# Graph attention kernel: layer norm and projection two tiles ahead of the neighbour search, the a1/a2 fold moved to TensorE, gathers following the search, and two scatters placed later among the gathers

## What was changed

- x is loaded by a stream of its own, two tiles ahead of the adjacency. The row sums and squares of the layer norm are taken on ScalarE with accumulating activations; VectorE keeps only the reciprocal.
- The fold of a1 and a2 becomes transposes and small matrix products on TensorE with copies on ScalarE, at tile 0. The first adjacency tile arrives in two halves, ahead of the weights.
- In the ring's first round each gather waits for the search only of those tiles whose buffer it overwrites.
- The ranking of the second half (`ranks(1)`) moves from before the main loop to the end of its first iteration, after `exponents(1)`. The scatter of the second half's records moves from after the gathers of tile 1 to after those of tile 4; `indices(1)` moves from iteration 5 to 8, `indices(0)` from tile 30 to 29.
- In the late stage the scatter of pair scores moves from after the gathers of tile 0 to after those of tile 3.

The diff, without the semaphores' declarations and a few lines that only rename a bank or clear a tile:

```diff
         wh_row = [front([ROW]) for u in both]
         dummy = front([ROW])
         a_fold = sb("a_fold", [P, KC, 2 * HEADS])
-        folding = carver(BUFS * SEG * SEGP + 2 * 5 * SEG * 8 + KC * D)
-        a_rows = folding([2, D])
-        fold_tmp = folding([D])
-        stats = [sb(f"stats{u}", [P, 6]) for u in both]
-        mean_var = [sb(f"mean_var{u}", [P, 2]) for u in both]
-        ln_scale = [sb(f"ln_scale{u}", [P, 1]) for u in both]
-        ln_shift = [sb(f"ln_shift{u}", [P, 1]) for u in both]
-        std = [sb(f"std{u}", [P, 1]) for u in both]
+
+        a_col = sb("a_col", [P, 2, KC])
+        a_block = sb("a_block", [P, KC * 2 * HEADS])
+        w0T = x_all[:, TILES - KC:TILES, :]
+        x_sum = [sb(f"x_sum{b}", [P, 1]) for b in bufs]
+        x_sq = [sb(f"x_sq{b}", [P, 1]) for b in bufs]
+        neg_mean = [sb(f"neg_mean{b}", [P, 1]) for b in bufs]
+        ln_scale = [sb(f"ln_scale{b}", [P, 1]) for b in bufs]
+        ln_shift = [sb(f"ln_shift{b}", [P, 1]) for b in bufs]
+        std = [sb(f"std{b}", [P, 1]) for b in bufs]
 
 
         at = [0]
...
         @block.sync
         def _(sp):
             sp.dma_start(pair_sb[:], pairs.rearrange("(p c) two -> p c two", c=PCOL)).then_inc(pair_in, 16)
-            sp.dma_start(w0_sb, w0.rearrange("(k p) n -> p k n", p=P)).then_inc(weights0_in, 16)
-            sp.dma_start(a_rows[:, 0, :], a1.partition_broadcast(P)).then_inc(weights0_in, 16)
-            sp.dma_start(a_rows[:, 1, :], a2.partition_broadcast(P)).then_inc(weights0_in, 16)
-            sp.dma_start(b4_row[:], b4.partition_broadcast(P)).then_inc(weights1_in, 16)
+
+            def load_x(t):
+                if t >= BUFS:
+                    sp.wait_ge(h_made, t - BUFS + 1)
+                if t == TILES - KC:
+                    sp.wait_ge(fold_ready, 1)
+                sp.dma_start(x_all[:, t, :], x_rows[t]).then_inc(x_in[t % BUFS], 16)
 
             def load(t):
                 b = t % BUFS
                 if t >= BUFS:
                     sp.wait_ge(adj_searched, t - BUFS + 1)
-                sp.dma_start(x_all[:, t, :], x_rows[t]).then_inc(x_in[b], 16)
                 sp.dma_start(adj_sb[b][:, :, 0:SEGW], adj_tiles[t]).then_inc(adj_in[b], 16)
 
             def load_records(g):
                 sp.wait_ge(rec_stored[g], 16 * GT)
                 sp.dma_start(rec[:, g * GT:(g + 1) * GT, :], rec_groups[g]).then_inc(rec_in, 16)
 
-            for t in range(TILES):
+            load_x(0)
+            for n, landed in enumerate((adj_first, adj_in[0])):
+                few = slice(n * SEG // 2, (n + 1) * SEG // 2)
+                sp.dma_start(adj_sb[0][:, few, 0:SEGW], adj_tiles[0][:, few, :]).then_inc(landed, 16)
+            load_x(1)
+            sp.dma_start(w0_sb, w0.rearrange("(k p) n -> p k n", p=P)).then_inc(weights0_in, 16)
+            for n, a in enumerate((a2, a1)):
+                sp.dma_start(a_col[:, n, :], a.rearrange("(c p) -> p c", p=P), allow_slow_non_contiguous=True
+                             ).then_inc(weights0_in, 16)
+            load_x(2)
+            for t in range(1, TILES):
                 load(t)
+                if t + 2 < TILES:
+                    load_x(t + 2)
+                if t == 3:
+                    sp.dma_start(b4_row[:], b4.partition_broadcast(P)).then_inc(weights1_in, 16)
                 if t == 2:
                     sp.wait_ge(dummy_made, 3)
                     sp.dma_start(table0_rows[TILES], dummy).then_inc(dummy_stored, 16)
...
                 at, own = RING0[s], caps(s)
                 for k in range(own + 1):
                     column = k if k < own else SLOTS
+
+                    if AFTER0[s] < 0:
+                        pool.wait_ge(adj_searched, TILES - BUFS + 1 + ((at + k + 1) * ROW - 1) // (SEG * SEGP))
                     g.indirect_dma_start(ring[:, at + k, :], None, table0,
                                          bass.IndirectOffsetOnAxis(ap=idx_all[:, s, column:column + 1], axis=0),
                                          bounds_check=N + P - 1, oob_is_err=False).then_inc(gath_in[s % GSEMS], 16)
...
             for u in both:
                 pool.wait_ge(wh_stored[u], 16 * TILES // 2)
             pool.wait_ge(dummy_stored, 16)
-            pool.wait_ge(adj_searched, TILES)
             pool.wait_ge(h_made, TILES)
             for s in range(TILES):
                 gather(s)
-                if s == 1:
+                if s == 4:
+                    pool.wait_ge(adj_searched, TILES)
                     scatter_records(1)
                 if s == 15:
                     pool.wait_ge(hit_idx_ready, 1)
...
 
             for s in range(TILES):
                 gather_late(s)
-                if s == 0:
+                if s == 3:
                     pool.wait_ge(hit_att_ready, 1)
                     pool.wait_ge(score_zeroed, 16 * 8)
                     g.indirect_dma_start(score_dram, bass.IndirectOffsetOnAxis(ap=hit_dst[:, 0:1], axis=0), hit_att[:],
...
                 act.wait_ge(wh_copied, 2 * t + 2)
                 act.dma_start(table0_rows[t], wh_row[u]).then_inc(wh_stored[u], 16)
 
-            def front(t):
-                u = t % 2
-                act.wait_ge(var_ready, t + 1)
-                s.activation(std[u][:], mean_var[u][:, 1:2], ACT.Sqrt, bias=eps_col[:, 0:1]).then_inc(std_ready, 1)
-                if t >= 1:
-                    turn_copy(t - 1)
-                act.wait_ge(ln_ready, t + 1)
+            def spread(t):
+
+                b = t % BUFS
+                act.wait_ge(x_in[b], 16 * (t // BUFS + 1))
                 if t >= 2:
                     act.wait_ge(h_turned, t - 1)
-                s.activation(h_sb[u], x_all[:, t, :], ACT.Relu, bias=ln_shift[u][:, 0:1],
-                             scale=ln_scale[u][:, 0:1]).then_inc(h_made, 1)
-                if t >= 2:
-                    copy_table(t - 2)
+                s.activation(h_sb[t % 2], x_all[:, t, :], ACT.Copy, accum_out=x_sum[b][:]).then_inc(ln_seq, 1)
+                act.wait_ge(ln_seq, 3 * t + 1)
+                s.activation(neg_mean[b][:], x_sum[b][:], ACT.Copy, scale=-1.0 / D).then_inc(ln_seq, 1)
+                act.wait_ge(ln_seq, 3 * t + 2)
+                s.activation(h_sb[t % 2], x_all[:, t, :], ACT.Square, bias=neg_mean[b][:, 0:1], accum_out=x_sq[b][:]
+                             ).then_inc(ln_seq, 1)
+                act.wait_ge(ln_seq, 3 * t + 3)
+                if t >= BUFS:
+                    act.wait_ge(scale_ready, t - BUFS + 1)
+                s.activation(std[b][:], x_sq[b][:], ACT.Sqrt, bias=eps_col[:, 0:1], scale=1.0 / D).then_inc(std_ready, 1)
+
+            def normalise(t):
+                b = t % BUFS
+                act.wait_ge(scale_ready, t + 1)
+                s.activation(ln_shift[b][:], neg_mean[b][:], ACT.Copy, scale=ln_scale[b][:, 0:1]).then_inc(shift_made, 1)
+                act.wait_ge(shift_made, t + 1)
+                s.activation(h_sb[t % 2], x_all[:, t, :], ACT.Relu, bias=ln_shift[b][:, 0:1],
+                             scale=ln_scale[b][:, 0:1]).then_inc(h_made, 1)
+
+            def fold():
+                for c in range(KC):
+                    act.wait_ge(w0_turned, c + 1)
+                    s.copy(w0T[:, c, :], bank[4 + c][:]).then_inc(w0T_ready, 1)
+                act.wait_ge(fold_summed, 1)
+                s.copy(a_fold[:].rearrange("p k h -> p (k h)"), bank[6][:, 0:KC * 2 * HEADS]).then_inc(fold_ready, 1)
 
             act.wait_ge(start_made, 1)
+            spread(0)
             for t in range(TILES):
-                front(t)
-            turn_copy(TILES - 1)
-            copy_table(TILES - 2)
+                normalise(t)
+                if t + 1 < TILES:
+                    spread(t + 1)
+                if t == 0:
+                    fold()
+                turn_copy(t)
+                if t >= 1:
+                    copy_table(t - 1)
             copy_table(TILES - 1)
 
             def probabilities(t):
...
             mm = nc.tensor.matmul
             turn = nc.tensor.transpose
             pe.wait_ge(consts_made, N_CONSTS)
-            pe.wait_ge(weights0_in, 48)
-            pe.wait_ge(fold_ready, 1)
+
+            def fold():
+                pe.wait_ge(weights0_in, 48)
+                for c in range(KC):
+                    for k in range(KC):
+                        last = turn(bank[4 + c][:, k * P:(k + 1) * P], w0_sb[:, k, c * P:(c + 1) * P], ident[:])
+                    last.then_inc(w0_turned, 1)
+                pe.wait_ge(a_block_ready, 4)
+                pe.wait_ge(w0T_ready, KC)
+                for k in range(KC):
+                    for c in range(KC):
+                        last = mm(bank[6][:, k * 2 * HEADS:(k + 1) * 2 * HEADS], w0T[:, c, k * P:(k + 1) * P],
+                                  a_block[:, c * 2 * HEADS:(c + 1) * 2 * HEADS], start=(c == 0), stop=(c == KC - 1))
+                last.then_inc(fold_summed, 1)
+                pe.wait_ge(fold_ready, 1)
 
             def project(t):
```

(81 more changed lines are left out.)

## The computation

```python
def gat(x, adj, W, a1, a2, ...):                     # layer 0
    Wh = einsum('nf,hfd->hnd', x, W)
    e_src = einsum('hnd,hd->hn', Wh, a1); e_dst = einsum('hnd,hd->hn', Wh, a2)
    e = where(adj > 0, leaky_relu(e_src[:, :, None] + e_dst[:, None, :], 0.2), -9e15)
    h = elu(einsum('hnm,hmd->hnd', softmax(e), Wh))
    return mlp(h)                                    # W1, W2, W3 with relu, then W4
h = maximum(layernorm(x), 0); x = x + gat(h, adj, ...)
h = maximum(layernorm(x), 0); x = x + pair_attention(h, adj, pairs, Wq, bq, Wk, bk)
```

## Where the time went without the edit

| what | value |
|---|---|
| median of 3 runs | 978.82 us (978.17 to 981.09) |
| profiled execution, its own time / span | 980.7 us / 978.9 us |
| DVE busy, whole span | 623.9 us (64%) |
| POOL busy, whole span | 583.0 us (60%) |
| PE busy, whole span | 623.9 us (64%) |
| ACT busy, whole span | 217.5 us (22%) |
| POOL waits for the last table row, ahead of the first gather | 74.7 us |
| POOL waits for sums of tiles in the main stage (6 waits) | 23.0 us, longest 18.1 |
| POOL waits for the pair scores in the late stage | 14.8 us |

### Profiler output for the unedited kernel

The page is one execution under the profiler, slowest core; times in us unless marked ns, Lnnn a source line. Parts: engine busy times, 40 slices in busy tenths (PEclk is TensorE's granted clock), DMA queues, the critical chain, the costliest instruction groups (busy, mean ns, idle before and its releaser), DMA issues. The chain is left out here.

```text
span 978.9 us, 8072 instructions
## 1 busy us (share of the span) xinstructions
PE 623.9 (64%) x2064; PEld 332.0 (34%) x2064; DVE 623.9 (64%) x1682; ACT 217.5 (22%) x392; POOL 583.0 (60%) x571
## 2 busy tenths in 40 slices
PE   0688787578760416888284868787328676477763
PEld 0344444234430305555152445442103232132321
DVE  6999999999971429878365687776052444424331
ACT  0223222122220012323231433344110111101110
POOL 5654565450017777776727777723357777777773
PEclk9987878788885658999687999999568988788888
DMA  9999999799428298776717777722435666646663
GB/s 296 360 358 365 363 342 320 231 341 354 179 67 252 43 244 278 207 208 178 203 56 207 209 200 207 205 89 95 151 114 147 190 194 193 177 141 191 185 179 107
DMA packets 96596, 206.10 MB, mean 211 GB/s; under 512 B 22696, under 2 KB 24485, under 8 KB 96546
## 3 DMA queue, kind: packets, MB, share of 16 engines
q0 software_dynamic: 39008, 110.48, 38.8%
q1 hardware_dynamic: 52930, 86.41, 27.5%
q10 hardware_dynamic: 4608, 8.65, 2.3%
HBM read 184.42 MB, written 28.37 MB: 217 GB/s over the span
## 5 line engine op out<-in xcount | busy, mean ns | idle before, releaser
L955 POOL DMA_INDIRECT arena<-table,idx_all x188 | 188.9, 1005 | 152.8 <-DMA table<-arena 74.7
L1288 PE MATMUL bank<-arena 128*128 128x512 f32 x312 | 162.7, 681 | 92.6 <-DMA arena<-table,idx_all 70.4
L999 POOL DMA_INDIRECT arena<-table,idx_all x156 | 157.5, 1009 | 49.7 <-issue 44.8
L1176 PE MATMUL bank<-arena 128*128 128x512 f32 x256 | 154.6, 760 | 44.6 <-ACT arena L1036 44.6
L1374 DVE FIND_INDEX8 arena<-ones,arena 128x8 uint32<-128x520 f32 x256 | 177.5, 694 | 0.0
L930 POOL DMA_INDIRECT pair_adj<-in_adj_dram,pair_idx x80 | 102.3, 1278 | 85.5 <-DMA pair_adj<-in_adj_dram,pair_idx 50.4
L1213 PE MATMUL bank<-ident,arena 128*128 128x128 f32 x752 | 96.4, 289 | 87.3 <-DVE arena L1482 87.3
L1288 PEld LDWEIGHTS bank<-arena 128*128 128x128 f32 x312 | 66.2, 218 | 189.2 <-issue 155.2
L1213 PEld LDWEIGHTS bank<-ident,arena 128*128 128x128 f32 x752 | 90.1, 150 | 107.4 <-DVE arena L1482 101.0
L1658 DVE TENSOR_TENSOR bank<-bank,x_all 128x512 f32<-128x512 f32 x32 | 22.3, 697 | 146.6 <-PE bank L1288 146.5
L1246 PE MATMUL bank<-mlp_w,arena 128*128 128x512 f32 x128 | 71.6, 690 | 56.3 <-DVE x_all L1500 54.7
(11 more groups left out here) (202 smaller groups left out, 783.8 us busy)
## 6 DMA issues: line engine op xcount, KB each, us to landing
arena<-in_adj_dram SPq DMA_DIRECT2D x32, 2048.0 KB, 11.7
table<-arena ACTq DMA_DIRECT2D x32, 264.0 KB, 6.6
x_all<-in_x_dram SPq DMA_DIRECT2D x32, 256.0 KB, 5.7
arena<-table,idx_all POOLq DMA_INDIRECT x344, 3.7
score_dram<-zeros SPq DMA_DIRECT2D x8, 256.0 KB, 16.8
score_in<-score_dram SPq DMA_DIRECT2D x8, 256.0 KB, 3.7
pair_adj<-in_adj_dram,pair_idx POOLq DMA_INDIRECT x80, 6.2
arena<-in_w_dram SPq DMA_DIRECT2D x1, 1024.0 KB, 5.4
```

The lines of the kernel that those rows point to most:

```text
L955: g.indirect_dma_start(ring[:, at + k, :], None, table0, bass.IndirectOffsetOnAxis(ap=idx_all[:, s, column:column + 1], axis=0), bounds_ch ...
L999: g.indirect_dma_start(ring[:, RING1[s] + k, 0:D], None, table1, bass.IndirectOffsetOnAxis(ap=idx_all[:, s, k:k + 1], axis=0), bounds_chec ...
L1176: mm(bank[2 + u][:], hT[u][:, k, :], w0_sb[:, k, :], start=(k == 0), stop=(k == KC - 1))
L1288: last = mm(bank[t % 4][:], edge_diag[t % 2][:, k, :], ring[:, RING1[t] + k, 0:D], start=(k == 0), stop=(k == caps(t) - 1))
```

## Expected

The prediction took VectorE's search to bound the front, with transfers allowing little less, and GpSimd's chain to set the end. It summed 978.8 - 39 + 26 - 3 + 10 to about 973 us and predicted 972, range 954 to 986.

## Timing with the edit

The edit cost 0.97% of the run time.

The kernel became slower: 988.56 us median (986.98 to 990.08) against 978.50 us for the kernel before (four runs now, the three of the page before among them), ratio 1.0097, 95% interval 1.0073 to 1.0121. The profiled execution took 986.98 us with a span of 984.9 us, 6.0 more than the span before.

The account below looks back on a forecast made before the run.

Parts of the forecast that it names:

- all three terms: Whole kernel: front minus 39 us, ring's first round plus 26 (about 3 absorbed by later short waits), pair scores plus 10.
- the front: Before the first gather: search starts near 8 us, first gather near 250 in place of 289.08, minus 39 us.
- the pair scores: Late stage: 25 gathers delay the score scatter from 715.72 to about 734; tile 4's gathers start near 764, plus 10 us.
- the ring's first round: Main stage: GpSimd idles through tile 1's sum and scatters later; tile 5's gathers at 96 us in place of 70, plus 26.
- VectorE alone would then end near 245: Front: search starting near 8 us, about 0.8 us of statistics taken from each tile's 7.76, ends near 245 us.
- Transfers as the limit of the front: Front: 84 MB at 363 GB/s take 232 us; last adjacency tile lands near 240, its search ends near 248.
- its way to a slower time: Front: saturated transfers hold back the last table rows, gathers start near 262 only, then about 985 us.
- less 3: After the ring's first round: later short waits absorb about 3 us of the plus 26.
- slower: Whole kernel: outcome slower by over 0.3%, chance 0.18; faster by over 0.3% had 0.64, within 0.3% had 0.18.

## Afterwards

### Why the prediction was wrong

The prediction said 972 us (range 954 to 986), a gain; the kernel took 988.56 us. The main cause of the slowdown is the order of work on GpSimd's queue. The record scatters were moved behind gathers that have to wait, and the scatter of pair scores, for which the first late softmax waits, behind 25 further gathers. With both scatters and the ranking back in their old places, and the whole front as changed, the kernel took 950.05 us against 979.79 before. With only the records and the ranking in their new places it took 973.24 us, with only the pair scores in theirs 960.88, and with all of them 988.56. The two losses, 23.2 and 10.8 us, add up to 34.0 and not to the 38.5 of both; no run shows what the other 4.5 us are, and the 988.56 were measured in an earlier session than the rest.

The prediction had all three terms, with the right signs, but missed a little on each, always to the same side, and so its sum came out on the wrong one. In the profiled executions it missed 12.0 us in all: 5.3 in the front, 3.7 at the end of the program, for which it had no term, 1.5 at the pair scores, 1.0 in the ring's first round and 0.4 elsewhere in the late stage.

1. **The front, forecast as minus 39 us: measured minus 33.7 in the changed kernel, minus 30.5 in the run of the front alone.** The step that failed is "VectorE alone would then end near 245", with the first gather near 250: it counted a start near 8 us and then an uninterrupted search. (The figures written beside it, a start 14 us earlier and 0.8 us less on each of 32 tiles, give 239.6 and not 245.) The start came at 7.49, and from the third tile on the search kept a pitch of 7.04 us a tile where no ranking or index work came between, close to the 7.0 forecast. But in the first two tiles VectorE stood still for 15.1 us after its first search instruction (0.66 + 1.56 + 6.44 + 1.09 + 5.39). 6.44 of it was the second adjacency tile, queued behind the weights and two tiles of x, and the rest was waits for ScalarE's deviations. The longest of those, 5.39 us, ended with ScalarE's square root at 36.53. ScalarE's timeline in the changed kernel shows what held it up: it stood in its own queue's copies for the fold, and then for TensorE, which projects tile 0 only after the fold, from 24.90 us on.

```profile
16.32 0.59 ACT L1103 COPY x_all<-bank 128x512 f32<-128x512 f32 x1 [3.11 <-PE bank L1223]
...
24.05 0.21 ACT L1105 COPY a_fold<-bank 128x64 f32<-128x64 f32 x1 [4.59 <-PE bank L1229]
...
32.06 0.59 ACT L1063 COPY arena<-bank 128x512 f32<-128x512 f32 x1 [4.24 <-PE bank L1254]
...
36.53 0.30 ACT L1090 ACTIVATE std<-x_sq,eps_col 128x1 f32<-128x1 f32 x1
```

   The search ended at 258.68 us; without the 15.1 us it would have ended near 243.6, an estimate by subtraction. The last table row, for which the first gather waits, hangs on VectorE too: the reciprocal for the last tile comes after the search two tiles earlier, at 243.05 us, ScalarE's queue issued the row's store at 252.46, and the first gather followed at 255.39 (in the four experiments at 257.4 to 258.6).

```profile
243.05 0.14 DVE L1429 RECIPROCAL ln_scale<-std 128x1 f32<-128x1 f32 x1
...
252.46 0.34 ACTq L1073 DMA_DIRECT2D table<-arena  x1
```

   That the waits account for the miss is read from this trace; no run was made without them.

2. **Transfers as the limit of the front: not so at its end.** The prediction had the last adjacency tile land near 240 and bound the search, and its way to a slower time was that saturated transfers hold back the last table rows. By stretches of the changed kernel (busy time of PE, weight loads, DVE, ACT and POOL; TensorE clock, DMA share, GB/s) the transfers are saturated early and far from it at the end, where VectorE is busy 19.35 of 20 us:

```profile
80.00:100.00 20.00, 15.50 (x52) 8.23 (x52) 19.48 (x72) 11.73 (x32) 8.82 (x7) 0.85 1.07 367
...
240.00:260.00 20.00, 11.05 (x36) 5.79 (x36) 19.35 (x71) 4.59 (x10) 3.70 (x4) 0.78 0.36 125
```

   The landing itself was forecast well: the saturated stretch ends at about 237 us, but the search of the tile that landed then ended some 21 us later, and after its stops in the first two tiles VectorE shows no wait for a transfer up to the end of the search. The slower side came about in another way than the one named.

3. **The ring's first round, forecast as plus 26 less 3: right in mechanism, plus 24.0 in the profile, 23 to 28 by medians.** Counted from the first gather, tile 5's gathers started at 95.5 us in place of 70.3, where 96 in place of 70 was forecast. Tile 3's gathers need the ring slots of tile 1, whose 16 rows VectorE scales in 8.69 us and TensorE sums from 302.60 us on; the gathers were let go at 312.12. (The row counts the 64 matmuls of tile 1 together with 12 of tile 2.)

```profile
302.60 10.03 PE L1281 MATMUL bank<-ident,arena 128*128 128x128 f32 x76 [35.81 <-DVE arena L1548]
```

   In the old order GpSimd issued the 16 record scatters (20 us) meanwhile; in the new one it stood idle for 25.69 us and then issued them. The ranks were written by 292.96 us, so the scatters could have gone during 19 of these idle microseconds, but they stood behind the waiting gathers and began at 330.42. The page "PSUM — Partial Sum Buffer" of the Trainium skill says (Engine vs sequencer instructions) that the queues of ScalarE, VectorE and GpSimd are strictly first in, first out; the trace agrees, with those 37 us between ranks and scatters. Of the loss, the ranking between the exponents and the scaling of tile 1 was 6 us rather than the 7.8 forecast: putting it back alone gave 982.07 us and left an idle of 19.67.

4. **The pair scores, forecast as plus 10: plus 11.5, and 3.7 more at the end of the program.** The late stage's first softmax waits for this scatter, and the sum of tile 1, which frees the ring for tile 4, follows the softmax. Behind 25 more gathers the scatter went out 18.2 us later, counted from the first gather of the late stage, just as forecast. GpSimd's two waits there, 14.82 us for the scores and 2.46 for tile 1's sum, became 16.54 ahead of the first output scatter and 12.24 for the sum: 28.8 us in place of 17.3. With this scatter alone put back the kernel took 973.24 us, 15.3 less. The 3.7 us after the last output scatter was not in the forecast; it is told below.

In sum: 978.8 - 39 + 26 - 3 + 10 stood against 978.9 - 33.7 + 24.0 + 11.5 + 0.4 + 3.7 = 984.8 of the profiled executions. A net of six microseconds from terms of 40 was too fine for front times known to 5 us, and a chance of 0.18 for "slower" left little room for that.

### What to carry to other kernels

On an engine that takes its work in order, as GpSimd does here, work that waits for nothing is worth most exactly where the next item has to wait: before moving such work, find which wait it now covers, since the number of issues stays the same and the idle does not. Here the place of 16 scatters, 20 us of issuing, was worth some 18 to 22 us. A request on which a whole stage depends, like the scatter ahead of the first softmax, should go ahead of gathers that only fill a ring, even if the queue seems to stand idle before it: filling a wait of 14.82 us with gathers made the stage 11.5 us longer. When an early gain of 30 us and losses of similar size come in one change, time the parts apart: here the front alone is worth 29.7 us, and the whole change costs 10.

### What was not expected

The stretch from the last output scatter to the end of the span is 12.4 to 12.5 us in all three kernels that have the score scatter after tile 3 (the changed one, the one with records and ranking put back, the one with the ranking alone put back), and 8.7 to 8.8 in all three that have it after tile 0 (the one before, the one with the score scatter alone put back, the one with both scatters and the ranking put back). In the traces of before and of the changed kernel no engine shows as busy in it after the scatter's own issue, which took 0.97 us, and the last transfer comes 8.2 and 8.3 us after that issue, so the extra time lies behind it. What the 3.7 us are is open; no run was made for it.

In the changed kernel VectorE also waited 19.66 us for the diagonal of the adjacency, whose load stands on SyncE's queue behind the late records:

```profile
358.30 0.19 DVE L1598 TENSOR_REDUCE flag_f<-diag 128x1 f32<-128x32 f32 x1 [19.66 <-DMA diag<-in_adj_dram]
```

GpSimd went on issuing through it, and its next wait for a sum of more than 0.3 us was 2.79 us at 452.45; the kernel with both scatters and the ranking put back, where VectorE works on the diagonal without that wait, has the same one (2.77 us). So this long wait of VectorE cost nothing that the profile shows.
